# Edge stage of a graph attention layer: half the tiles take their bias on VectorE, and ScalarE computes the source rows' statistics

**Profiler page.** How to read it: one execution, slowest core, us unless ns; L and a number is a source line. 1 busy time by engine, 2 the same in 40 slices (tenths; PEclk the granted TensorE clock), 3 DMA queues, 4 the chain that set the end, 5 groups by cost and what they waited for, 6 DMA issues and landing times. The chain is left out here.

```text
span 2150.3 us, 41260 instructions
## 1 busy us (share of the span) xinstructions
PE 2018.5 (94%) x9820; PEld 1435.8 (67%) x9820; DVE 2041.9 (95%) x6429; ACT 1777.1 (83%) x4625; POOL 1458.1 (68%) x1793
## 2 busy tenths in 40 slices
PE   5899999999999999999998999999999999999991
PEld 4677777777777777777775666676676666666660
DVE  7899999999999999999997699999999999999986
ACT  4899999999999999999996576777776776767762
POOL 4766666656565656666787578777888787888834
PEclk9999999999999999999998999999999999999995
DMA  4699999999999999999998323333333333333311
GB/s 148 162 281 280 271 279 277 276 270 277 280 272 282 280 274 279 274 273 281 291 309 225 108 86 113 111 110 107 106 106 110 110 110 108 103 111 110 111 67 49
DMA packets 124090, 412.77 MB, mean 192 GB/s; under 512 B 22080, under 2 KB 23444, under 8 KB 123984
## 3 DMA queue, kind: packets, MB, share of 16 engines
q0 software_dynamic: 56976, 177.29, 38.6%
q1 hardware_dynamic: 67008, 234.41, 28.4%
HBM read 259.41 MB, written 155.48 MB: 193 GB/s over the span
## 5 line engine op out<-in xcount | busy, mean ns | idle before, releaser
L1429 PE MATMUL y_ps<-wd_sb,hTe 128*128 128x257 f32 x3136 | 792.2, 395 | 0.0
L1429 PEld LDWEIGHTS y_ps<-wd_sb,hTe 128*128 128x128 f32 x3136 | 567.5, 191 | 150.5 <-issue 84.4
L1210 ACT ACTIVATE xn<-xt,xbias,rsqrt 128x256 f32<-128x256 f32 x784 | 406.6, 589 | 24.6 <-DVE xbias L663 19.7
L433 POOL TENSOR_TENSOR rsqrt<-rsqrt,nhalf 128x8 f32<-128x8 f32 (+1 forms) x200 | 329.7, 1648 | 15.7
L1248 ACT ACTIVATE prodT<-y_ps 128x256 f32<-128x256 f32 x784 | 288.3, 372 | 5.7 <-PE y_ps L1429 5.7
L431 POOL TENSOR_TENSOR rsqrt<-moments,guard 128x8 f32<-128x8 f32 (+1 forms) x200 | 40.7, 204 | 369.9 <-DVE moments L654 359.1
L507 POOL DMA_INDIRECT xt<-in_x,idx_b x197 | 249.9, 1269 | 59.4 <-issue 57.7
L645 DVE BATCH_NORM_STATS2 xstats<-xt 128x6 f32<-128x256 f32 x784 | 273.9, 411 | 4.3 <-DMA xt<-in_x 4.3
L613 POOL DMA_INDIRECT out_rows<-ut,idx_b x197 | 228.3, 1159 | 53.2 <-issue 53.2
L743 DVE TENSOR_TENSOR wy<-y_ps,lns_bc 128x514 f32<-128x514 f32 x392 | 248.0, 673 | 8.4 <-ACT prodT L1248 8.4
L500 POOL DMA_INDIRECT xsrc<-in_x,idx_b x196 | 215.4, 1099 | 58.9 <-issue 53.6
(11 more groups left out here) (196 smaller groups left out, 4004.4 us busy)
## 6 DMA issues: line engine op xcount, KB each, us to landing
xt<-in_x SPq DMA_DIRECT2D x196, 512.0 KB, 6.7
ut<-in_x POOLq DMA_DIRECT2D x100, 512.0 KB, 7.0
out_rows<-ut SPq DMA_DIRECT2D x100, 512.0 KB, 5.8
vs<-in_x POOLq DMA_DIRECT2D x96, 512.0 KB, 7.0
out_rows<-vs SPq DMA_DIRECT2D x96, 512.0 KB, 5.7
states<-acc SPq DMA_DIRECT2D x49, 536.0 KB, 2.8
xt<-in_x,idx_b POOLq DMA_INDIRECT x197
out_rows<-ut,idx_b POOLq DMA_INDIRECT x197, 2.5
```

The source lines that it names most:

```text
L433: nc.gpsimd.tensor_tensor(rsqrt2[:, b, lo:hi], rsqrt2[:, b, lo:hi], nhalf[:, lo:hi], ALU.pow).then_inc(rsqrt_ready, 1)
L1210: last = nc.scalar.activation(xn[:, b, r * F:(r + 1) * F], xt[:, j % XS, r * F:(r + 1) * F], ACT.Identity, bias=xbias[:, b, r:r + 1], scal ...
L1429: last = nc.tensor.matmul(y_ps[:, r, 0:F + 1], hT[:, b, (C * r + c) * P:(C * r + c + 1) * P], wd_sb[:, c, :], start=False, stop=(c == C - 1))
```

**Old kernel.**

| | before |
|---|---|
| median of 3 runs | 2152.66 us (2150.66 to 2154.15) |
| profiled execution, its own time | 2152.04 us |
| its span | 2150.3 us |
| TensorE matmuls (PE) busy | 2018.5 us, 94% |
| TensorE weight loads (PEld) busy | 1435.8 us, 67% |
| VectorE (DVE) busy | 2041.9 us, 95% |
| ScalarE (ACT) busy | 1777.1 us, 83% |
| GpSimd (POOL) busy | 1458.1 us, 68% |

**Task.**

```python
h = jnp.maximum(_layernorm(x, axis=-1), 0.0)
q = (h @ Wq + bq).reshape(n, H, D); k = (h @ Wk + bk).reshape(n, H, D); v = (h @ Wv + bv).reshape(n, H, D)
score = jnp.einsum('ehd,ehd->eh', q[src], k[dst]) / np.sqrt(D)
a = jnp.exp(score - segment_max(score, dst)[dst])
sa = a / segment_sum(a, dst)[dst]
rst = segment_sum(v[src] * sa[..., None], dst).reshape(n, HD)
skip = h @ Wskip + bskip
gate = sigmoid(concatenate([skip, rst, skip - rst]) @ Wg + bg)
rst = gate * skip + (1.0 - gate) * rst
rst = (rst - rst.mean(-1)) * rsqrt(rst.var(-1) + 1e-05) * ln_scale + ln_bias
out = x + where(rst > 0, rst, prelu_alpha * rst)
```

**Modification.** The bias matmuls stay for the first two tiles of a group. For tiles 2 and 3 they are gone; VectorE adds a bias row, spread over all partitions by GpSimd at the start of the stage, as it moves these tiles from PSUM to SBUF, where ScalarE copied them before. The statistics of source rows, which were two VectorE instructions a tile (bn_stats and bn_aggr), become two ScalarE activations a tile with a running sum: the mean, scaled by one over the square root of F, and the mean square of the difference. VectorE undoes that scale in a bias instruction of its own. The copy of the scores by ScalarE now waits for the addition of the same bank. The first two groups keep their statistics on VectorE. Declarations of semaphores are left out.

```diff
...
         meta = sb("meta", [P, GF, META])
         rows_idx = sb("rows_idx", [P, GF, 3 * R], i32)
         meta_b = sb("meta_b", [P, 2, META])
+        vs_bias = gate_rows[:, :, :].rearrange("p a f -> p (a f)")[:, 0:2 * HV].rearrange("p (a v) -> p a v", a=2)
+        stat_scr = [setup_scr[:, :], g13_bc[:, :], g23_bc[:, :], wd_sb[:, 0, 0:F]]
         idx_b = sb("idx_b", [P, EU, 3 * R], i32)
         xsrc = sb("xsrc", [P, XR, R * F])
         estats = sb("estats", [P, 2, 2 * R, 6])
...
                     for r in range(e_rows(i + 3)):
                         gather_dst(i + 3, j + 3, r)
+            rows = vs_bias[:, 0, :].rearrange("p (h v) -> p h v", h=H)
+            pool.wait_ge(setup_done, 2)
+            nc.gpsimd.memset(vs_bias[:, :, :], 0.0).then_inc(bias_step, 1)
+            pool.wait_ge(bias_step, 1)
+            nc.gpsimd.memset(rows[:, :, V - 1], 1.0).then_inc(bias_step, 1)
+            nc.gpsimd.tensor_copy(rows[:, :, 0:D], bv_bc[:, :].rearrange("p (h d) -> p h d", h=H)).then_inc(bias_step, 1)
+            nc.gpsimd.tensor_copy(rows[:, :, D], ubias[:, :]).then_inc(bias_step, 1)
+            nc.gpsimd.tensor_copy(vs_bias[:, 1, 0:F], bskip_bc[:, :]).then_inc(bias_step, 1)
+            nc.gpsimd.tensor_tensor(vs_bias[:, 1, F:F + 1], wmean[:, C:C + 1], bgate_bc[:, :], ALU.add).then_inc(bias_step, 1)
             e_steady(pool, e_step, 0, GF + 4)
             for s in range(US):
...
                 b = j % 2
                 dve.wait_ge(e_stats_ready, g + 1)
                 nc.vector.memset(wait_mark[:, 0:1], 0.0)
-                for r in range(R, R + 1) if e_fix(g, 0) else range(2 * R):
+                for r in range(R, R + 1) if e_fix(g, 0) else range(0 if isinstance(g, int) and g < 2 else R, 2 * R):
                     last = nc.vector.bn_aggr(emom[:, b, r, :], estats[:, b, r, :])
                 last.then_inc(e_mv_ready, 1)
...
                 b = j % 2
                 lo, hi = root_columns(i)
                 dve.wait_ge(e_rstd_ready, i + 3)
+                if lo == 0 and e_past(i, 0):
+                    dve.wait_ge(e_var_ready, R * (i + 1 if not e_fix(i, 2) else G - 2))
+                    nc.vector.scalar_tensor_tensor(out=ebias[:, b, 0:R], in0=emom[:, b, 0:R, 0], scalar=-F ** 0.5, in1=erstd[:, b, 0:R],
+                                                   op0=ALU.mult, op1=ALU.mult)
+                    lo = R
                 nc.vector.scalar_tensor_tensor(out=ebias[:, b, lo:hi], in0=emom[:, b, lo:hi, 0], scalar=-1.0, in1=erstd[:, b, lo:hi],
                                                op0=ALU.mult, op1=ALU.mult).then_inc(e_xbias_ready, 1)
...
                 dve.wait_ge(e_max_ready, g + 1)
                 nc.vector.tensor_tensor(expo[:, :], seq[:, j % 2, :], seg_max[:, j % 2, :], ALU.subtract).then_inc(e_expo_ready, 1)
+            def edge_bias_add(g, j, r):
+
+                if not e_past(g, -1) and r == 2:
+                    dve.wait_ge(bias_step, 6)
+                if isinstance(g, int) and g == 2 and r == 2:
+                    dve.wait_ge(dense_written, 1)
+                dve.wait_ge(e_vs_ps_ready, R * g + r + 1)
+                dve.wait_ge(e_score_ready, 2 * g + r - 1)
+                nc.vector.tensor_tensor(vs[:, j % 4, r, :, :], vs_ps[:, r % 2, :, 0:HV], vs_bias[:, :, :], ALU.add).then_inc(e_vs_added, 1)
+
             def edge_values(g, j):
                 weight = aw[:, j % 2, :].rearrange("p (h t) -> p h t", t=R + 1)[:, :, 1:R + 1].rearrange("p h r -> p r h")
                 dve.wait_ge(e_aw_ready, g + 1)
-                dve.wait_ge(e_vs_copied, R * g + R)
+                dve.wait_ge(e_vs_copied, 2 * g + 2)
+                dve.wait_ge(e_vs_added, 2 * g + 2)
                 nc.vector.tensor_tensor(wv[:, :, :].rearrange("p r (h v) -> p r h v", h=H),
                                         vs[:, j % 4, :, 0, :].rearrange("p r (h v) -> p r h v", h=H),
                                         weight.unsqueeze(3).to_broadcast([P, R, H, V]), ALU.mult).then_inc(e_wv_ready, 1)
...
                 if step == 0:
                     if e_fix(g, 0):
                         dve.wait_ge(fix_step, 8)
-                        dve.wait_ge(e_vs_copied, R * G + 1)
+                        dve.wait_ge(e_vs_copied, 2 * G + 1)
                     else:
                         dve.wait_ge(e_acc_ready, 5 * g + 5)
                     nc.vector.tensor_scalar(rden[:, :].rearrange("p (r h) -> p r h", h=H), a[:, :, :, V - 1], TINY, None, ALU.max).then_inc(e_gate_step, 1)
...
                 for n in range(4):
                     if mixed:
                         edge_coefficients(i - 2, j - 2, n)
-                    if loaded_next and not e_fix(i, 2):
-                        edge_stat(i + 2, j + 2, n)
                 if mixed:
                     edge_mix(i - 2, j - 2)
                 if scored:
...
                     edge_root(i, j, 1)
                 if normed:
                     edge_positive(i - 3, j - 3)
+                if edges:
+                    edge_bias_add(i, j, 2)
                 if gated:
                     edge_logit(i - 1, j - 1, 4)
                 if rooted:
...
                     edge_row(i - 3, j - 3)
                 if rooted:
                     edge_bias(i, j)
+                if edges:
+                    edge_bias_add(i, j, 3)
             e_steady(dve, e_step, 0, GF + 3)
...
+            def source_mean(g, j, r):
+
+                if r == 0:
+                    act.wait_ge(src_loaded[j % XR], 16 * R * (e_turns(g, j, XR, 0) + 1))
+                    act.wait_ge(e_xbias_ready, g - 1)
+                nc.scalar.activation(stat_scr[r], xsrc[:, j % XR, r * F:(r + 1) * F], ACT.Identity, scale=F ** -1.5,
+                                     accum_out=emom[:, j % 2, r, 0:1]).then_inc(e_mean_ready, 1)
+
+            def source_variance(g, j, r):
+
+                act.wait_ge(e_mean_ready, R * (g - 2) + r + 1)
+                nc.scalar.activation(stat_scr[r], xsrc[:, j % XR, r * F:(r + 1) * F], ACT.Square, scale=-F ** -0.5,
+                                     bias=emom[:, j % 2, r, 0:1], accum_out=emom[:, j % 2, r, 1:2]).then_inc(e_var_ready, 1)
+
             def edge_seed(i, j):
                 b = j % 2
...
                 hi = 3 * R if e_live(i, -2) else 2 * R
                 if e_live(i, 2):
                     act.wait_ge(e_mv_ready, i + 3)
+                if e_live(i, 2) and e_past(i, 0) and not e_fix(i, 2):
+                    act.wait_ge(e_var_ready, R * (i + 1))
                 if e_live(i, -2):
                     act.wait_ge(e_mmv_ready, i - 1)
                 nc.scalar.activation(elog[:, lo:hi], emom[:, b, lo:hi, 1], ACT.Ln, bias=root_add[:, 0:1]).then_inc(e_log_ready, 1)
...
                 if e_past(g, -4) and r == 0:
                     act.wait_ge(e_mix, 4 * (g - 4) + 3)
                 act.wait_ge(e_vs_ps_ready, R * g + r + 1)
-                if r >= 2 and not e_fix(g, 0):
-                    act.wait_ge(e_score_ready, 2 * g + r - 1)
                 nc.scalar.copy(vs[:, j % 4, r, :, :], vs_ps[:, r % 2, :, 0:HV]).then_inc(e_vs_copied, 1)
             def edge_scores(g, j, m):
+                act.wait_ge(e_score_ready, 2 * g + m + 1)
+                act.wait_ge(e_vs_added, 2 * g + m + 1)
                 if e_past(g, -2):
                     act.wait_ge(e_expo_ready, g - 1)
                 nc.scalar.copy(seq[:, j % 2, :].rearrange("p (h t) -> p h t", t=R + 1)[:, 2 * m:2 * m + 2, 1:R + 1],
...
                 scored = e_live(i, -1) and not e_fix(i, -1)
                 if e_live(i, 1) and not e_fix(i, 1) and e_past(i, -1):
                     edge_norm(i + 1, j + 1, 0)
+                sourced = e_live(i, 2) and not e_fix(i, 2)
+                if sourced:
+                    for r in range(R):
+                        source_mean(i + 2, j + 2, r)
                 if edges:
                     edge_keys(i, j, 0)
                 if scored:
                     edge_weights(i - 1, j - 1)
+                if sourced:
+                    for r in range(2):
+                        source_variance(i + 2, j + 2, r)
                 if e_live(i, 0):
                     edge_copy(i, j, 0)
                 if e_live(i, 1) and not e_fix(i, 1):
...
                     edge_copy(i, j, 1)
                 if e_live(i, 1):
                     edge_norm(i + 1, j + 1, 1)
+                if sourced:
+                    for r in range(2, R):
+                        source_variance(i + 2, j + 2, r)
                 if edges:
                     edge_keys(i, j, 1)
                 if e_live(i, 1):
...
                 if e_live(i, -3):
                     edge_negative(i - 3, j - 3)
                 if edges:
-                    edge_copy(i, j, 2)
                     edge_scores(i, j, 0)
                 if e_live(i, -1):
                     act.wait_ge(e_logit_ready, i)
                     nc.scalar.activation(eexp[:, (j - 1) % 2, :], logit[:, :], ACT.Exp, scale=-1.0).then_inc(e_eexp_ready, 1)
```

(34 more changed lines are left out.)

**Effect.** Change in run time: +1.0%.

The changed kernel takes 2174.45 us (2172.22 to 2174.96), 21.8 us more than before; the ratio is 1.0102 with a 95% interval of 1.009 to 1.0114. It is slower, by about what the prediction named as the strongest way to be slower (2172 us), and outside its range on the slow side.

A forecast was written before the change was run, and what follows sets the result against it. TensorE and VectorE were taken as almost full in the edge stage, with VectorE setting the step after the change. 49 times some 0.2 us gave 9 us less: 2144 us, range 2122 to 2172.

The forecast's parts named there:

- the strongest way to be slower: Edge stage: score copy waits for last addition, ScalarE's longer chain returns late to VectorE; 0.4 us a step, 2172 us; slower 0.30.
- TensorE's lost matmuls: Edge stage: four of eight bias matmuls go, 0.62 us; 30 us over 49 steps if TensorE alone set the step.
- VectorE's own work: Edge stage: 1.1 us a step saved on statistics, 1.4 us added by evictions and a bias instruction; grows about 0.3 us.
- The forecast sum: Edge stage: 49 times some 0.2 us a step, 9 us less in all.
- VectorE's wait of 0.62 us a step: Edge stage, VectorE waiting for the keys: can vanish, leaving a step about 0.2 to 0.3 us shorter, set by VectorE.
- step of 19.2 us: Edge stage before the change: about 19.2 us a step, from two products per step, 52 in 500 us.
- The passes that were to fit ScalarE's waits: Edge stage: ScalarE loses two copies, gains eight passes of about 372 ns, fitting waits such as 1.68 us before the keys.

**Why the prediction was wrong.**

**The main cause.** The change put VectorE's last bias addition and ScalarE's new passes into one loop between the two engines, and a lap of it takes 19.42 us, where a step had taken 18.94 us. ScalarE's score copy now waits for VectorE's last addition; behind the copy ScalarE has the normalization, the new mean passes, the keys, the variances and the seeds (first values of the reciprocal roots, which VectorE refines), 14.5 us without a wait, and VectorE waits for the keys (0.54 us a step) and the seeds (0.30 us) and makes the next additions 5.0 us after the seeds. The 0.48 us more times some 47 steps are 22.6 us, about the measured 21.8 us. It is shown by shortening the loop with the same instructions and the same work: when the scores were copied before the addition, and GpSimd was relieved of three scatters in four, so that output rows stayed unwritten, a step took 18.83 us and the kernel 2140.9 us, where the changed kernel so relieved took 2169.8 us and the kernel before so relieved 2146.9 us.

**What held.** That TensorE's lost matmuls would not set the gain was right. VectorE's own work was forecast to grow by about 0.3 us a step; it grew from 18.32 to 18.58 us. The forecast sum, 9 us less, is even near what the change is worth with the loop shortened: 6 us, 2140.9 against 2146.9 us with GpSimd relieved.

**The step that failed.** The prediction let VectorE's wait of 0.62 us a step vanish and so took VectorE's work alone for the step. The wait did not vanish, it grew to 0.84 us. The sum adds up each engine's work and does not follow the ring that the new wait closes. The prediction did name that ring as the strongest way to be slower, at 0.4 us a step and 2172 us, where 0.48 us were measured, but it gave slower only a chance of 0.30 and did not work out the length of a lap. Its step of 19.2 us was a mean over 500 us with some longer steps in it; the usual step was 18.94 us, and no term of the sum hangs on the difference.

**The passes that were to fit ScalarE's waits.** The step failed by place more than by size. Eight passes took 3.6 us a step (four means start 0.40 us apart, four variances about 0.50 us), against 372 ns each, 3.0 us, in the forecast; each is also followed by an instruction that reads the accumulator (187 ns for the means), which overlaps with the passes. But ScalarE still waited 3.75 us a step, now ahead of the two score copies and no longer ahead of the keys, where the passes stood. The statistics alone, in the kernel before, cost almost nothing: 2154.1 us, a ratio of 1.0011 (1.0001 to 1.0021). There ScalarE's step begins when TensorE is done and not behind VectorE.

**Why neither part is a gain alone.** The eviction by VectorE without moving the statistics took 2229.1 us: VectorE's steps of 19.3 us early in the stage, already longer than the 18.94 us before, became 20.8 us on average once it had to wait for gathered rows. The change needs the statistics moved to pay for the additions, and moving them puts ScalarE into the loop.

**The limit that the prediction did not see.** It left GpSimd out, which is busy for 68% of the span and for 80% of the stretch from 1400 to 1900 us. Counted with its issue gaps of 0.30 us it has hardly any room in a step of 18.94 us. It does not set the kernel before or the changed one: without three scatters in four they gained 4 to 5 us each, kept their steps (18.94 and 19.40 us) and stayed 22.9 us apart. But it held up the shorter loop: with all scatters the kernel that copies the scores first took 2199.2 us, and 2140.9 us when GpSimd was relieved. It is also the likely reason, seen in the waits for gathered rows but not isolated, why the means moved one step ahead gave back only 10 us (2164.2 us) and why the eviction alone took 78 us more than the kernel before (2229.1 against 2151.1 us). Neither of the two other orders made the full kernel faster than before.

**What to carry to other kernels.**

When a change makes one engine's small copy wait for another engine's late work, follow the new chain once round and compare the lap with the step, before adding up what each engine gains. Idle time can only be filled where it lies: an engine that waits ahead of the new dependence has no room behind it. And count the issue gaps of an engine that issues indirect DMAs: 80% busy was nearly a full step here, and this kernel, with several engines near the limit, gave back on GpSimd what a shorter loop would have saved.

**What the runs showed of the hardware.**

GpSimd's time for an indirect DMA is not fixed. The gathers of source rows took 1007 ns at least, 1048 ns in the middle and 1305 ns at most in the kernel before, and up to 2071 ns where the scores were copied first; scatters reached 2.33 us. With the eviction alone on VectorE, the timeline has a scatter of 2.33 us issued at 1598.03 us, under VectorE's weighting of the values (from 1597.89 us, two inputs in SBUF), and a gather of 1.01 us at 1612.34 us, under the statistics of source rows (from 1611.95 us). In the kernel before, none of the 76 issues longer than 1.3 us (of 532 between 1200 and 2080 us) lay under the statistics of gathered rows or under the product of queries and keys, which reads one input from PSUM; they lay mostly under instructions with two SBUF inputs, though not every issue under such an instruction was long. The Trainium skill, GPSIMD Engine Reference, section Specifications, says that GpSimd shares its SBUF interfaces with VectorE, with contention when VectorE has two SBUF inputs; the traces agree, but no run here isolated it. It would explain why GpSimd kept up with a step of 18.94 us in the kernel before and took 20.6 to 20.8 us a step in the kernels with the eviction alone and with the scores copied first, where VectorE does other work under each issue.

Why the score copy and the addition are kept in an order at all: the Trainium skill, PSUM — Partial Sum Buffer, section "PSUM bank collisions raise a hardware error", says that two engines may not access the same bank in the same partitions at once, reads included. No run here shows it, as every kernel keeps the two apart.
